# First cross-attention: keys in chunks of 128, loads over two queues, and three small jobs issued from ScalarE

## The edit

The chunk is 128 keys long, so 13 chunks hold 1664 keys, and all that reads the keys, in later layers too, has this size. The pack `small` is loaded in two pieces: its first four columns early by ScalarE, with the three masks, and the rest by SyncE after the key loads. ScalarE issues each batch's row of deviations and mask row, right after it has copied the deviations. ScalarE also makes the floor of the key norms, which VectorE made. In the start of the pipeline the deviations of batch 1 move behind the squares of batch 0, and the variances of batches 1 and 2 move behind the copy of the query weights and behind the key sums of batch 0.

```diff
--- before.py
+++ after.py
@@ -27,7 +27,7 @@
 P = 128
 B, S, D = 8, 64, 128
 NK, DC = 1601, 96
-KP = 124
+KP = P
 NCH = (NK + KP - 1) // KP
 KEYS = KP * NCH
 CW = DC + 2
@@ -40,6 +40,8 @@
 PI = 3.141592653589793
 HALF_ULP = 12582912.0
 E8, FC = 8, 4
+HEAD = 4
+LN_FLOOR = float(np.log(64.0e-16))
 
 
 class Flag:
@@ -153,15 +155,21 @@
 def stage_setup(g):
 
     nc = g.nc
-    f = flags(g, consts=1, late_consts=1, x_in=16, small_in=16, mask_in=48, own_in=32, mask_row_in=16)
+    f = flags(g, consts=1, late_consts=1, x_in=16, head_in=16, small_in=16, mask_in=48, own_in=32, mask_row_in=16)
 
     def sp(e):
         e.dma_start(g.x[:, :, :], g.a["x"].rearrange("b s d -> (b s) d").rearrange("(t p) d -> p t d", p=P)).then_inc(f["x_in"].sem, 16)
-        e.dma_start(g.w["small"], g.a["small"]).then_inc(f["small_in"].sem, 16)
         e.dma_start(g.w["l0x"], g.a["l0x"]).then_inc(g.w_in["l0x"].sem, 16)
+
+    def act(e):
+
+        e.dma_start(g.w["small"][:, 0:HEAD], g.a["small"][:, 0:HEAD]).then_inc(f["head_in"].sem, 16)
         e.dma_start(g.m8, g.a["mask_bk0"].bitcast(U8).rearrange("(b k) -> b k", b=B)).then_inc(f["mask_in"].sem, 16)
         e.dma_start(g.k8, g.a["mask_bf1"].bitcast(U8).rearrange("(b k) -> b k", b=1)).then_inc(f["mask_in"].sem, 16)
         e.dma_start(g.t8, g.a["mask_tok"].bitcast(U8).partition_broadcast(P)).then_inc(f["mask_in"].sem, 16)
+
+    def load_small(e):
+        e.dma_start(g.w["small"][:, HEAD:], g.a["small"][:, HEAD:]).then_inc(f["small_in"].sem, 16)
 
     def pool(e):
         ln, p = g.link["pool"], nc.gpsimd
@@ -217,8 +225,8 @@
         p.tensor_tensor(g.cr_lo[:, :, 0:DC], g.own_rows[:, :, 0:DC], g.cr_hi[:, :, 0:DC], ALU.subtract).then_inc(f["late_consts"].sem, 1)
         e.wait_ge(f["late_consts"].sem, f["late_consts"](1))
 
-    g.pool_late, g.pool_own, g.load_own, g.setup = pool_late, pool_own, load_own, f
-    return dict(sp=sp, pool=pool, dve=nothing, pe=nothing, act=nothing)
+    g.pool_late, g.pool_own, g.load_own, g.load_small, g.setup = pool_late, pool_own, load_own, load_small, f
+    return dict(sp=sp, pool=pool, dve=nothing, pe=nothing, act=act)
 
 
 def table(g, name="natural_log_exp_and_others"):
@@ -323,6 +331,7 @@
     ksq = [late.take((NCH + 1) * P).rearrange("p (c n) -> p c n", n=P)[0:KP] for _ in range(2)]
     stats, mv = late.take(6 * NCH)[0:KP], late.take(2 * NCH)[0:KP]
     floor = [late.take(NCH + 1)[0:KP] for _ in range(3)]
+    lnfloor = late.take(1)
     lnv, std = late.take(NCH)[0:KP], late.take(NCH)[0:KP]
     rstd = [late.take(NCH)[0:KP] for _ in range(4)]
     stdT = [late.take(KP)[0:NCH] for _ in range(2)]
@@ -371,7 +380,13 @@
     def std_row(e, b):
 
         e.wait_ge(f["c_stdT_sb"].sem, f["c_stdT_sb"](b + 1))
+        if b == 0:
+            e.wait_ge(f["l0_mask"].sem, f["l0_mask"](1))
+        if b >= 3:
+
+            e.wait_ge(f["s_mm"].sem, f["s_mm"](NGS * (b - 2)))
         e.dma_start(ctxT[b % 3][DC:DC + 1, :], stdT[b % 2]).then_inc(std_in[b % 3].sem, 16)
+        load_mask(e, b)
 
     def sp(e):
         for b in range(3):
@@ -379,21 +394,14 @@
             load_T(e, b)
         for b in range(3, RB):
             load_rows(e, b)
-        e.wait_ge(f["l0_mask"].sem, f["l0_mask"](1))
-        std_row(e, 0)
-        for b in range(3):
-            load_mask(e, b)
-        std_row(e, 1)
+        g.load_small(e)
         for name in ("l0a", "l0f", "l1x"):
             e.dma_start(g.w[name], g.a[name]).then_inc(g.w_in[name].sem, 16)
         for b in range(B):
-            if b + 2 < B:
-                std_row(e, b + 2)
             if b + 3 < B:
 
                 e.wait_ge(f["s_mm"].sem, f["s_mm"](NGS * (b + 1)))
                 load_T(e, b + 3)
-                load_mask(e, b + 3)
             if b >= 2 and b + RB - 2 < B:
 
                 e.wait_ge(f["o_mm"].sem, f["o_mm"](b - 1))
@@ -419,6 +427,7 @@
         ln(p.memset(padrow, MASKED))
         for i in range(3):
             ln(p.memset(floor[i][:, LAT:LAT + 1], 64.0e-16))
+        ln(p.memset(lnfloor, LN_FLOOR))
         p.memset(padrow[:, 0:S], 0.0).then_inc(f["l0_zero"].sem, 1)
         e.wait_ge(f["l0_zero"].sem, f["l0_zero"](1))
 
@@ -445,7 +454,7 @@
     def dve(e):
         ln, v = g.link["dve"], nc.vector
         e.wait_ge(setup["x_in"].sem, setup["x_in"](16))
-        e.wait_ge(setup["small_in"].sem, setup["small_in"](16))
+        e.wait_ge(setup["head_in"].sem, setup["head_in"](16))
         e.wait_ge(setup["consts"].sem, setup["consts"](1))
         ln1["dve"](e)
         e.wait_ge(f["l0_lat_zero"].sem, f["l0_lat_zero"](1))
@@ -475,11 +484,11 @@
                 i = v.bn_aggr(mv[:, 2 * c:2 * c + 2], stats[:, 6 * c:6 * c + 6])
             i.then_inc(f["c_var"].sem, 1)
             e.wait_ge(f["c_var"].sem, f["c_var"](b + 1))
-            ln(v.tensor_scalar(floor[b % 3][:, 0:NCH], mv.rearrange("p (c two) -> p c two", two=2)[:, :, 1], 1e-5, 64.0e-16, ALU.add, ALU.mult))
 
         def key_sums(b):
 
             e.wait_ge(f["k_sq"].sem, f["k_sq"](NKS * (b + 1)))
+            e.wait_ge(f["c_std"].sem, f["c_std"](b + 1))
             if b >= 1:
                 e.wait_ge(f["k_inv"].sem, f["k_inv"](b))
             ln(v.tensor_reduce(ksum, ksq[b % 2].rearrange("p c (h d) -> p c h d", h=2), AX.X, ALU.add))
@@ -492,14 +501,14 @@
         v.tensor_scalar(qinv, g.ps[:, 3, :], 64.0e-16, None, ALU.max).then_inc(f["q_max"].sem, 1)
         e.wait_ge(f["q_inv"].sem, f["q_inv"](1))
         v.scalar_tensor_tensor(out=qn, in0=g.ps[:, 2, :], scalar=qfac, in1=qinv, op0=ALU.mult, op1=ALU.mult).then_inc(f["q_ready"].sem, 1)
-        variances(1)
 
         e.wait_ge(f["l0_F"].sem, f["l0_F"](1))
         for h in range(2):
             i = v.tensor_copy(wall[0:DC + 1, :, S * h:S * h + S], g.ps[0:DC + 1, 2 + h, :].rearrange("p (b q) -> p b q", b=B))
         i.then_inc(f["l0_F_dve"].sem, 1)
+        variances(1)
+        key_sums(0)
         variances(2)
-        key_sums(0)
 
         def scores(b, j):
 
@@ -573,6 +582,7 @@
             if b >= 4:
                 e.wait_ge(f["c_scaled"].sem, f["c_scaled"](b - 3))
             ln(a.activation(lnv, mv.rearrange("p (c two) -> p c two", two=2)[:, :, 1], ACT.Ln, bias=g.eps5[0:KP, :]))
+            a.activation(floor[b % 3][:, 0:NCH], lnv, ACT.Exp, bias=lnfloor[0:KP, :])
             a.activation(std, lnv, ACT.Exp, scale=0.5)
             a.activation(rstd[b % 4], lnv, ACT.Exp, scale=-0.5).then_inc(f["c_std"].sem, 1)
             e.wait_ge(f["c_std"].sem, f["c_std"](b + 1))
@@ -582,6 +592,7 @@
             if b >= 2:
                 e.wait_ge(std_in[(b - 2) % 3].sem, 16 * ((b - 2) // 3 + 1))
             a.activation(stdT[b % 2], misc[0:NCH, 256:256 + KP], ACT.Copy).then_inc(f["c_stdT_sb"].sem, 1)
+            std_row(e, b)
 
         def squares(b, i):
             k, n, c0 = NKS * b + i, len(KGROUPS[i]), KGROUPS[i][0]
@@ -624,14 +635,14 @@
         ln(a.activation(qsq, qinv, ACT.Ln))
         a.activation(qinv, qsq, ACT.Exp, scale=-0.5).then_inc(f["q_inv"].sem, 1)
         deviations_T(0)
-        deviations(1)
-        deviations_T(1)
         for i in range(NKS):
             squares(0, i)
         e.wait_ge(f["l0_F_lat"].sem, f["l0_F_lat"](1))
         for h in range(2):
             i = a.activation(wlat[:, :, S * h:S * h + S], g.ps[:, 4 + h, :].rearrange("p (b q) -> p b q", b=B), ACT.Copy)
         i.then_inc(f["l0_F_act"].sem, 1)
+        deviations(1)
+        deviations_T(1)
         inverses(0)
         deviations(2)
         deviations_T(2)
```

## The computation

```python
def _L0_xattn_ref(x, latents, mask, ln_x_g, ln_x_b, ln_l_g, ln_l_b, qn_g, kn_g, Wq, Wkv, Wlkv, Wo, bo):
    ...
    def rmsnorm(x, gamma):
        norm = jnp.sqrt(jnp.sum(x * x, axis=-1, keepdims=True)) * x.shape[-1] ** (-0.5)
        return x / jnp.maximum(norm, RMS_EPS) * gamma
    ...
    xn = layernorm(x, ln_x_g, ln_x_b)            # x: the 1601 keys of a batch
    ln = layernorm(latents, ln_l_g, ln_l_b)      # latents: the 64 tokens of a batch
    q = ln @ Wq.T
    kv = jnp.concatenate([xn @ Wkv.T, ln @ Wlkv.T], axis=1)
    ...
    qn = rmsnorm(q, qn_g) * SCALE                # two heads of 64
    kn = rmsnorm(k, kn_g)
    attn = jnp.einsum('bhid,bhjd->bhij', qn, kn)
    ...
    attn = jnp.where(full_mask[:, None, None, :], attn, -jnp.finfo(attn.dtype).max)
    attn = jax.nn.softmax(attn, axis=-1)
    out = jnp.einsum('bhij,bhjd->bhid', attn, v)
    out = out.transpose(0, 2, 1, 3).reshape(b, m, INNER)
    return out @ Wo.T + bo
```

## The kernel as it stood

| | |
|---|---|
| time, median of 3 runs | 599.01 us |
| the profiled execution's own time / its span | 600.91 us / 599.1 us |
| spans of the 8 cores | 588.8 to 599.1 us |
| busy in the span: PE, DVE, ACT, POOL | 377.4, 367.8, 191.3, 179.8 us |
| chain that ended last: PE, DVE, SyncE's queue, DMA | 44%, 36%, 5%, 5% |
| of it line L369 (issue of loads of key rows) / L2334, L2331 (top-32 selection on VectorE) | 3% / 3%, 3% |
| idle of PE before L699, which the profile puts down to a transfer | 29.7 us |

### One profiled run, no edit

How to read it: one execution, slowest core, us unless ns; L and a number is a source line. 1 busy time by engine, 2 the same in 40 slices (tenths; PEclk the granted TensorE clock), 3 DMA queues, 4 the chain that set the end, 5 groups by cost and what they waited for, 6 DMA issues and landing times.

```text
span 599.1 us, 6835 instructions; the slowest of 8 cores (588.8 to 599.1 us)
## 1 busy us (share of the span) xinstructions
PE 377.4 (63%) x2478; PEld 301.0 (50%) x2478; DVE 367.8 (61%) x864; ACT 191.3 (32%) x367; POOL 179.8 (30%) x151
## 2 busy tenths in 40 slices
PE   0500868887889142338998876979996450372458
PEld 0200768787777022316887664547895320361334
DVE  3730297989657899664689453253474359937344
ACT  1200243333321166251555103324563232101422
POOL 4410033433372295000343202982442201421000
PEclk9999996979878675665799666866998556555559
DMA  7338120320000300009940000000001920000000
GB/s 187 122 124 212 57 69 18 113 92 10 1 1 0 84 1 1 0 0 324 316 158 1 1 1 1 2 0 1 1 2 25 257 112 1 1 0 0 1 1 3
DMA packets 5550, 34.45 MB, mean 57 GB/s; under 512 B 1035, under 2 KB 1748, under 8 KB 4748
## 3 DMA queue, kind: packets, MB, share of 16 engines
q1 hardware_dynamic: 5516, 34.01, 18.9%
HBM read 33.86 MB, written 0.03 MB: 57 GB/s over the span
## 4 chain that ended last, share of the span: by engine, by line
PE 44%; DVE 36%; issue 6%; SPq 5%; DMA 5%; ACT 3%; DVEq 0%; ACTq 0%
DMA room<-room 5%; PE banks L699 4%; SPq L369 3%; PE banks L732 3%; PE banks L1474 3%; DVE room L2334 3%; DVE room L520 2%; DVE room L2331 2%; PE banks L1495 2%; PE banks L1511 2%; PE banks L1725 2%; PE banks L1496 2%; PE banks L1497 2%; SPq L362 2%; PE banks L1512 2%
## 5 line engine op out<-in xcount | busy, mean ns | idle before, releaser
L1308 POOL TENSOR_TENSOR room<-room 124x768 bf16<-124x768 f32 (+1 forms) x24 | 41.1, 1713 | 121.8 <-ACT room L1347 99.8
L442 POOL TENSOR_TENSOR room<-room 124x1792 f32<-124x1792 f32 x7 | 23.5, 3360 | 98.2 <-ACT room L606 98.2
L699 PE MATMUL banks<-room 97*124 97x128 f32 x208 | 34.2, 340 | 29.7 <-DMA room<-room 29.7
L1370 DVE TENSOR_REDUCE room<-banks 128x1 f32<-128x512 f32 x64 | 34.5, 572 | 29.7 <-PE banks L1474 29.3
L699 PEld LDWEIGHTS banks<-room 97*124 97x124 f32 x208 | 33.3, 250 | 29.9 <-issue 29.9
L1346 ACT ACTIVATE room<-banks 124x768 bf16<-124x768 f32 (+1 forms) x32 | 27.7, 864 | 45.5 <-PE banks L1497 44.0
L592 ACT ACTIVATE room<-banks 124x512 f32<-124x512 f32 (+1 forms) x32 | 16.8, 543 | 68.1 <-PE banks L699 67.6
L485 DVE TENSOR_REDUCE room<-room 124x28 f32<-124x1792 f32 x8 | 16.1, 2009 | 29.6 <-ACT room L592 29.6
L1495 PE MATMUL banks<-room,ctxT_hi 97*124 97x256 bf16 x104 | 32.4, 312 | 1.0 <-issue 1.0
L1496 PE MATMUL banks<-room,ctxT_hi 96*124 96x256 bf16 x104 | 31.8, 306 | 0.0
L1497 PE MATMUL banks<-room,ctxT_lo 96*124 96x256 bf16 x104 | 31.6, 304 | 0.0
(11 more groups left out here) (547 smaller groups left out, 1005.5 us busy)
## 6 DMA issues: line engine op xcount, KB each, us to landing
room<-in_ctx_rows SPq DMA_DIRECT2D x10, 617.1 KB
room<-in_moe SPq DMA_DIRECT2D x1, 6144.0 KB, 28.7
room<-in_ctx_T SPq DMA_DIRECT2D x9, 604.5 KB, 5.5
room<-in_moe SPq DMA_DIRECT2D x1, 4100.0 KB, 25.8
room<-in_l1s SPq DMA_DIRECT2D x1, 2048.0 KB, 9.9
room<-in_l1x SPq DMA_DIRECT2D x1, 1920.0 KB, 26.1
room<-in_l2x SPq DMA_DIRECT2D x1, 1920.0 KB, 34.6
room<-in_moe_b SPq DMA_DIRECT2D x1, 1024.0 KB, 27.9
```

What stands on the lines that cost most here:

```text
L699: d = t.matmul(KB[i % 2][:, j, :], ctxT[b % 3][0:DC + 1, KP * c:KP * c + KP], keys_w[0:DC + 1, :], start=True, stop=True)
L1308: eng.tensor_tensor(pl[k % 3][:, 0:n, :], pf[k % 2][:, 0:n, :], ph[k % 3][:, 0:n, :], ALU.subtract).then_inc(sem, 1)
L1370: v.tensor_reduce(pm[:, u // 4, u % 4:u % 4 + 1], unit_bank(b, u)[:, 0:n], AX.X, ALU.max).then_inc(f["x_red"].sem, 1)
```

## A guess before measuring

The prediction took the kernel to be transfer-bound where the change acts, with all engines still from 40 to 60 us. Its terms, -33.5 - 1 + 3 + 1.2 + 1 + 1, gave about -28, so 570.5 us, between 561 and 580.

## On the chip

The kernel now needs 5.6% less time.

The changed kernel takes 564.58 us, the median of 4 runs (563.93 to 569.40), against 599.05 us, the median of 4 runs of the kernel before (598.81 to 610.70); the ratio is 0.9443, with a 95% interval of 0.9378 to 0.9508. That is 34.5 us less.

What follows compares the result with a forecast made beforehand.

Steps and rivals of the forecast that it cites:

- The start of the keys: Key projections of batch 0: start near 28 us, not 61.5, 33.5 us earlier; smaller first piece of `small` may give 1 more.
- Loads of 124 partitions use about a quarter of the DMA engines, and 128 use all: Key loads between 20 and 40 us: 100 GB/s, DMA engines 26% busy with 124 partitions; 128 should use all engines.
- ScalarE's own queue lands the row early: First row of deviations: ScalarE issues it at about 24 us on its own queue, landing within some 3 us.
- The refill gives back 3 us: Start of pipeline: variances of batches 1 and 2, formerly done during the standstill, now lie in the working pipeline, costing 3 us.
- Later layers give back 1.2 for the top-32 selection and 1 for the rest: Later: selection scans 3.2% more keys, L2334 and L2331 being 36 us, costing 1.2 us; other longer reads about 1.
- A lower clock later, 1 us: TensorE after the start: less idle time early may lower its granted clock later, costing 1 us.
- The way to the other side, ScalarE held in issuing for 6.14 us each: ScalarE's 16 transfers: 98 us held against some 49 idle, making about 615 us; slower had a chance of 0.03.

## Looking back

### Why the prediction was right, and which term it lacked

The main cause of the 34.5 us (599.05 to 564.58 us, ratio 0.9443) is that the key rows were loaded by transfers of 124 partitions, which kept only about a quarter of the DMA engines busy. The first row of deviations, which the key projections need, waited behind them for 28.71 us, and no engine worked from 40 to 60 us. With the chunk made 128 keys long, and nothing else changed, the kernel takes 0.9469 of the time before. With chunks of 124 and the loads of rows cut into 112 and 12 partitions it takes 0.9528. Times below that are not of the whole kernel are medians of the 8 cores in one execution, unless the text names a core.

- **The start of the keys, 33.5 us earlier, and 1 more by the smaller first piece of `small`.** Right: the median core starts them at 28.0 us in place of 62.0, 34.0 us earlier. On the slowest core the row of deviations took 5.28 us to land and not 3, but it left at 23.03 us and not 24, as VectorE no longer waits for the whole of `small`: its first statistics start at 5.14 us in place of 6.76.
- **Loads of 124 partitions use about a quarter of the DMA engines, and 128 use all.** Right: 100 GB/s at a share of 0.26 became 308 at 0.91. The Trainium skill, "DMA: Bandwidth & Descriptors", section "Why a DMA increments its semaphore by 16 and not by 1", says that a transfer runs on the largest number of engines up to 16 that divides the size of the slowest dimension on both of its sides. An estimate by that rule is 4 engines for 124 partitions, and 16 for 112 and for 128. The trace agrees: 0.26 of 16 engines is 4.2.
- **ScalarE's own queue lands the row early.** True, but it is not needed, though the prediction worked its 33.5 us out from it. The chunk alone starts the keys at 31.6 us with the row in SyncE's order. All of the change but the chunk (the queue, the new order, the new place of the floor) starts them at 29.6 us and gives a ratio of 0.9630. The two parts take away the same wait, so their gains (0.0531 and 0.0370) don't add up to the 0.0557 of both. The second one leaves the slow loads: the turned keys of batch 3, issued at 47.23 us, land 28.97 us later, and TensorE sits idle for 4.10 us ahead of their projections.
- **The refill gives back 3 us.** Right in size for its stretch: from the start of the keys to the first maximum over them it took 14.1 us in place of 11.5. With the old order put back at the start of the pipeline, that stretch took 11.6 us, yet the layer ended at the same time (152.8 and 152.9 us).
- **The missing term: the pipeline behind the refill.** The sum of -28 us had no term for it, and this is the step that failed: from the first maximum to the end of the layer the kernel took 110.3 us in place of 116.4. The part of it that the runs explain is the floor of the key norms, an operation on 13 numbers per partition that moved from VectorE to ScalarE. On VectorE it takes 0.17 us undisturbed, but up to 2.98 us when it meets GpSimd's subtraction of the maxima; five of them in the pipeline took 8.25 us on the slowest core. Put back alone, it raised the ratio from 0.9443 to 0.9564 (7 us) and the end of the layer from 152.9 to 161.1 us; put on VectorE at a place where GpSimd rests, the ratio was 0.9424. From the first maximum to the last, the four kernels in which the floor is held took 94.0 to 97.9 us (before 95.2, chunk alone 94.6, loads cut in two 94.0, floor put back 97.9), and the three with 128-key chunks in which it is not held took 90.2 to 92.4 (the whole change 90.2, the old order at the start 91.5, the floor where GpSimd rests 92.4). Single cores of one kernel differ by more than that.
- **What moving the floor is worth depends on the rest.** The 7 us are not to be added to the gain of the chunk: the chunk alone, with the floor still held on VectorE, gives 0.9469, which is not told apart from the 0.9443 of the whole change. With the longer chunk, the new queue and the new order, but the floor left on VectorE, the ratio is 0.9564, worse than the chunk alone (intervals 0.9516 to 0.9611 and 0.9429 to 0.9509). So the new queue and order cost something that moving the floor gives back. In these two kernels the refill takes 15.3 and 11.9 us, and the way from the first maximum to the last 97.9 and 94.6; no run takes this apart further.
- **Later layers give back 1.2 for the top-32 selection and 1 for the rest.** Near for the first: that layer took 81.0 us in place of 79.5. But the two lines L2331 and L2334 are 2% and 3% of the chain that ended last before the change (not 3% each), some 27 us and not 36. They themselves grew by only 0.8 us: a replacement over the longer row takes 1878 ns in place of 1823, and a search for the maxima 1894 in place of 1841. For the rest nothing is seen: from the end of the first layer to the last addition it is 401.0 and 401.7 us in all.
- **A lower clock later, 1 us.** Not seen in the later layers. In the refill it is: on the slowest core TensorE's granted clock was 0.50 from 30 to 50 us. Further on in the first layer the clock went the other way: on core 3, before, it fell from 1.00 to 0.64 behind 3.37 us in which TensorE sat idle, and its 26 projections took 4.68 us; after, it stayed at 1.00 behind 0.70 us, and they took 3.13.
- **The way to the other side, ScalarE held in issuing for 6.14 us each.** It did not come: the 16 issues took about 0.81 and 0.58 us, 11 us in all. They are not all in idle time (five of the eight exponentials start only when an issue ends, at 113.95 us for one where GpSimd was done at 113.12), but on that core no exponential is on the chain that ended last.

The median core's parts, -34.0, +2.6, -6.1 and +0.7 us, come to -36.8 where the sum had -28. The measured 564.6 us lies in the lower part of the range, 561 to 580 us, by the -6.1 above all, and by the 3.2 us expected for the later layers and the clock, of which 0.7 came. The slowest core sets the time, and gained less than the median (the last addition came at 560.6 us in place of 596.5, against 554.0 in place of 591.1). On it the stretch from the start of the keys to the first maximum took 18.5 us and not 14.1, at the clock of 0.50 named above. Why that clock differs by core isn't shown.

### What to carry to other kernels

Look at the share of the DMA engines beside the rate before blaming bandwidth or a queue. Here 100 GB/s at a share of 0.26 was a transfer of an awkward partition count, 124. Its shape could be mended by padding to 128, or by a split into a part of 112 partitions, a multiple of 16, and a rest. Before adding up two mends of one wait, measure what each does alone. And price a small VectorE operation by its longest instance: a maximum of 2.98 us beside a median of 0.17 was a sign that it met something. Its place or its engine can then be worth more than its length, and how much more depends on what else stands around it.

### What the runs showed of the hardware

- **A transfer of 124 partitions.** With key rows loaded by transfers of 124 partitions the trace has the DMA engines at a share of 0.26 and 100 GB/s; with the same loads cut into 112 and 12 partitions, at 1.02 and 293 GB/s.
- **VectorE held by GpSimd.** A scalar operation over 13 numbers, from SBUF to SBUF, that starts while GpSimd subtracts in SBUF ends with it: at 140.23 and 140.20 us in the kernel before, at 116.85 and 116.83 us with the floor put back on VectorE. VectorE's scaling of scores, which reads one operand from PSUM and one from SBUF, ran 1.23 us beside the same GpSimd operation, undisturbed (its mean is 1.23 us). The Trainium skill, "SBUF — State Buffer", section "Who interferes with whom", says that such a scalar operation in a mode that takes both ports and a GpSimd operation exclude each other for a whole instruction, and that a VectorE operation with one SBUF input outside these modes does not contend. Both traces agree; in which mode the floor ran, no run shows.
- **A short idle time of TensorE cost twice.** An idle wait of 3.37 us stood ahead of a lower clock, one of 0.70 us did not. Windows of core 3 around the same batch's key projections, before (idle stretch, then projections) and after; the columns are us, busy of PE, PEld, DVE, ACT and POOL, clock, DMA share and GB/s:

```profile
142.00:145.60 3.60, 0.24 (x3) 0.04 (x1) 3.57 (x3) 0.00 (x0) 0.55 (x1) 1.00 0.00 0
145.70:150.50 4.80, 4.80 (x29) 4.80 (x30) 2.54 (x4) 1.43 (x3) 0.00 (x0) 0.64 0.01 3
```

```profile
115.60:116.30 0.70, 0.02 (x1) 0.03 (x1) 0.70 (x2) 0.05 (x1) 0.00 (x0) 1.00 0.00 0
116.40:119.60 3.20, 3.20 (x29) 3.20 (x30) 2.51 (x4) 1.41 (x3) 0.00 (x0) 1.00 0.00 0
```

A granted clock of 1.00 is the level of 2.4 GHz, and 0.64 a mean of the levels of 1.2 and 2.4 GHz. There are 26 projections in both; before they took 4.68 us, after 3.13.
- **A releaser to doubt.** In the changed kernel the profile puts TensorE's wait of 4.21 us ahead of 64.00 us down to a transfer, and has that transfer's 3.80 us on the chain that ended last:

```profile
60.18 3.80 DMA room<-room
```

```profile
60.73 3.22 DVE L529 TENSOR_REDUCE room<-room 128x128 f32<-128x1792 f32 x1
...
64.00 0.48 PE L755 MATMUL banks<-ident,room 128*128 128x128 f32 x1 [4.21 <-DMA room<-room]
```

By the program L755 waits for no transfer, but for VectorE's maximum, which ends at 63.95 us; the transfer lands at 63.98.
